# Expert fills one by one in one PSUM bank; preparation, turned rows and logarithm in the bank of C; a new order on ScalarE

## What was changed

Bank 7 now holds expert fills alone, and the down product counts as two fills, one for each half of the slots, each evacuated by itself. The preparation (z and bc), the turned rows of the next slots and the logarithm move to bank 6, that of C: the preparation goes after the second weighing (hc_done at 4 st + 3) and before C's third copy, the turned rows after the third weighing, and the logarithm after the fourth. ScalarE evacuates the preparation at k = 3, ahead of its decay, the turned rows at k = 4, the first down half at k = 6 followed by the logarithm, and the second at k = 7, after C's first copy, which now waits for dt_n. The stores of dt and dtx are issued later on the DMA queue, GpSimd's dtx product moves from k = 3 to k = 5 and its second scatter from k = 5 to k = 6. The tile zl in SBUF is gone; dt_n reads the logarithm from PSUM.

```diff
@@ -148,7 +148,6 @@
...
         ze = sb("ze", [P, KD, Q])
-        zl = sb("zl", [P, KD, Q])
         bcv = sb("bcv", [2 * N, Q])
@@ -166,8 +165,10 @@
...
         map_ps = bank[:, 4, 0:E * LPE]
-        z_ps = m_ps[:, 0, :]
-        bc_ps = m_ps[0:2 * N, 1, 0:Q]
+        z_ps = bank[:, 6, 0:KD * Q]
+        bc_ps = bank[0:2 * N, 6, KD * Q:(KD + 1) * Q]
+        zl_ps = bank[:, 6, KD * Q:2 * KD * Q].rearrange("p (k t) -> p k t", k=KD)
+        turn_ps = bank[:, 6, :].rearrange("p (k s) -> p k s", s=SL)
@@ -220,6 +221,8 @@
...
         evac_done = sem("evac_done")
+        xgt_filled = sem("xgt_filled")
+        xgt_done = sem("xgt_done")
         c_ready = sem("c_ready")
@@ -243,7 +246,8 @@
...
-        FZ, FD, FT, FS = HC // 2, HC // 2 + 1, HC // 2 + 2, HC // 2 + 3
+        FD = HC // 2
+        FS = FD + SJ
@@ -438,12 +442,13 @@
...
                         sp.dma_start(xnt[:, bo, gh, :], src).then_inc(xnt_in, 16)
-                    store_dt(NG + 1 + st, seq1 % 2, q1)
-                    store_dtx(NG + 1 + st, seq1 % 2, q1)
                     next_b(0)
...
                         next_dtx(0)
+                    store_dt(NG + 1 + st, seq1 % 2, q1)
+                    if last:
                         next_dtx(1)
+                    store_dtx(NG + 1 + st, seq1 % 2, q1)
                     next_c(1)
@@ -454,19 +459,19 @@
...
                     if s == SPE - 1:
-                        sp.wait_ge(fill_done, st * FS + HC // 2 - 1 + 2)
+                        sp.wait_ge(fill_done, st * FS + FD)
                         settle(sp)
...
                     next_c(0)
-                    sp.wait_ge(evac_done, st * FS + FZ + 3)
+                    sp.wait_ge(bcv_done, NG + 2 + st + 1)
                     settle(sp)
...
                     if s == SPE - 1:
-                        sp.wait_ge(fill_done, st * FS + FD + 2)
+                        sp.wait_ge(fill_done, (st + 1) * FS)
                         settle(sp)
@@ -581,8 +586,8 @@
             def turn_slots(buf):
...
                     for j in range(SJ):
-                        mm = turn(m_ps[:, kk, j * P:(j + 1) * P], xg[:, buf, j, kk * P:(kk + 1) * P], True)
-                mm.then_inc(fill_done, 1)
+                        mm = turn(turn_ps[:, kk, j * P:(j + 1) * P], xg[:, buf, j, kk * P:(kk + 1) * P], True)
+                mm.then_inc(xgt_filled, 1)
...
             def sum_states(th):
@@ -604,7 +609,7 @@
...
             pe.wait_ge(map_ready, 1)
-            pe.wait_ge(bcv_done, NG + 2)
+            pe.wait_ge(dt_done, NG + 3)
             pe.wait_ge(xg_in, 16 * SJ)
@@ -617,12 +622,13 @@
...
                     def free(f):
...
-                        pe.wait_ge(evac_done, st * FS + f + 2)
+                        pe.wait_ge(evac_done, st * FS + f + 1)
                         settle(pe)
...
                     def moe_up(f):
...
                             pe.wait_ge(w1_in, 16 * (e + 1))
+                            pe.wait_ge(xgt_done, st + 1)
                         free(f)
@@ -631,16 +637,15 @@
...
-                    def moe_down():
-                        pe.wait_ge(w2_in, 16 * (e + 1))
-                        free(FD)
-                        for j in range(SJ):
-                            for c in range(HC):
-                                pe.matmul(m_ps[:, j, :], ht[:, c, j * P:(j + 1) * P], w2_sb[:, c, :],
-                                          start=(c == 0), stop=False)
-                            mm = pe.matmul(m_ps[:, j, :], ones3[:], b2_p[:, bass.ds(e * D, D)],
-                                           start=False, stop=True)
-                        mm.then_inc(fill_done, 1)
+                    def moe_down(j):
+                        if j == 0:
+                            pe.wait_ge(w2_in, 16 * (e + 1))
+                        free(FD + j)
+                        for c in range(HC):
+                            pe.matmul(m_ps[:, j, :], ht[:, c, j * P:(j + 1) * P], w2_sb[:, c, :],
+                                      start=(c == 0), stop=False)
+                        pe.matmul(m_ps[:, j, :], ones3[:], b2_p[:, bass.ds(e * D, D)],
+                                  start=False, stop=True).then_inc(fill_done, 1)
...
                     def quad(i):
@@ -649,9 +654,10 @@
                     def prepare():
...
                         pe.wait_ge(xnt_in, 16 * (hf + 2 + ng // 2))
-                        free(FZ)
+                        pe.wait_ge(hc_done, st * 4 + 3)
+                        settle(pe)
                         prep_z(par, q)
-                        prep_bc(par, q).then_inc(fill_done, 1)
+                        prep_bc(par, q).then_inc(prep_filled, 1)
...
                     def y_turned(th):
@@ -666,21 +672,23 @@
...
                     moe_up(2)
+                    if ng == 0:
+                        y_turned(0)
+                    prepare()
                     moe_up(3)
                     if ng == 0:
-                        y_turned(0)
+                        skip(0)
                     quad(1)
-                    prepare()
+                    pe.wait_ge(xg_in, 16 * SJ * (st + 2))
+                    pe.wait_ge(hc_done, st * 4 + 4)
+                    turn_slots((s + 1) % 2)
                     if ng == 0:
-                        skip(0)
                         y_turned(1)
-                    moe_down()
+                    moe_down(0)
                     quad(2)
...
                         skip(1)
-                    pe.wait_ge(xg_in, 16 * SJ * (st + 2))
-                    free(FT)
-                    turn_slots((s + 1) % 2)
+                    moe_down(1)
                     quad(3)
@@ -758,7 +766,7 @@
...
             def log_part(p):
                 act.wait_ge(ze_done, p + 1)
-                act.activation(zl[:], ze[:], ACT.Ln, bias=1.0).then_inc(l_done, 1)
+                act.activation(zl_ps, ze[:], ACT.Ln, bias=1.0).then_inc(l_done, 1)
@@ -775,9 +783,10 @@
...
-            def slots_in(value):
-                act.wait_ge(fill_done, value)
-                act.activation(xgt[:].rearrange("p k s -> p (k s)"), bank[:, 7, :], ACT.Copy).then_inc(evac_done, 1)
+            def slots_in(turned):
+                act.wait_ge(xgt_filled, turned)
+                act.activation(xgt[:], turn_ps, ACT.Copy).then_inc(xgt_done, 1)
+                act.wait_ge(xgt_done, turned)
...
             def y_down(th, value):
@@ -792,9 +801,9 @@
...
                 decay(k, k)
+            slots_in(1)
             act.wait_ge(c_in[1], 16 * R)
             act.activation(c_ps, c_sb[:, 1, 0:HALF], ACT.Copy).then_inc(c_ready, 1)
-            slots_in(1)
@@ -806,7 +815,7 @@
...
                     def filled(f):
...
-                        act.wait_ge(fill_done, st * FS + f + 2)
+                        act.wait_ge(fill_done, st * FS + f + 1)
                         settle(act)
...
                     def up_out(f):
@@ -818,23 +827,24 @@
...
                     def prep_out():
-                        filled(FZ)
-                        evac_z(p)
-                        evac_bc(p).then_inc(evac_done, 1)
...
-                    def down_out():
-                        act.wait_ge(o_scattered, 16 * SJ * (st + 1))
-                        act.wait_ge(gate_ready, st + 2)
-                        filled(FD)
-                        for j in range(SJ):
-                            ins = act.activation(o_sb[:, s % 2, j, :], m_ps[:, j, :], ACT.Copy, scale=gate[:, j:j + 1])
-                        ins.then_inc(evac_done, 1)
+                        act.wait_ge(prep_filled, p + 1)
+                        evac_z(p).then_inc(v_done, 1)
+                        evac_bc(p).then_inc(bcv_done, 1)
+                        act.wait_ge(bcv_done, p + 1)
...
+                    def down_out(j):
+                        if j == 0:
+                            act.wait_ge(o_scattered, 16 * SJ * (st + 1))
+                            act.wait_ge(gate_ready, st + 2)
+                        filled(FD + j)
+                        act.activation(o_sb[:, s % 2, j, :], m_ps[:, j, :], ACT.Copy,
+                                       scale=gate[:, j:j + 1]).then_inc(evac_done, 1)
...
                     def c_copy(i):
...
                             act.wait_ge(c_in[1], 16 * R * (st + 2))
-                            act.wait_ge(hc_done, 4 * st + 5)
+                            act.wait_ge(dt_done, p + 2)
                         else:
@@ -870,6 +880,9 @@
...
                         tng, tgh = ts % HPB, ts // HPB % 2
+                        if k == 3:
+                            prep_out()
+                            c_copy(2)
                         if tng == 0 and tk < GPP:
@@ -880,34 +893,33 @@
...
                         if k == 1:
                             up_out(1)
+                            if ng == 0:
+                                y_down(0, 4 * st + 1 + NSUM0)
                         if k == 2:
                             up_out(2)
-                            c_copy(2)
```

(24 more changed lines are left out.)

## What the kernel has to compute

```python
xn = layernorm(x)
# state space: dt, b and c from xn
dt = softplus(xn @ dt_w.T + dt_b);  A = -exp(log_A)
b = xn @ B_w.T + B_b;               c = xn @ C_w.T + C_b
h[t] = exp(A * dt[t]) * h[t-1] + (dt[t] * xn[t]) * b[t]
y[t] = sum_n(h[t] * c[t]) + D_skip * xn[t]
# experts: each token goes to its two best, up to cap rows for each expert
h_e = relu(rows_e @ w1[e] + b1[e]);  out_e = h_e @ w2[e] + b2[e]
y_moe[token] = sum_k gate[token, k] * out[expert_k, slot_k]
return x + y + y_moe
```

## Baseline

| | before |
|---|---|
| time, median of 3 | 4293.46 us (4292.68 to 4299.51) |
| time of the profiled execution | 4296.45 us |
| its span | 4294.8 us |
| VectorE (DVE) busy | 3802.4 us, 89% |
| GpSimd (POOL) busy | 3295.6 us, 77% |
| TensorE (PE) busy | 3274.5 us, 76% |
| ScalarE (ACT) busy | 2523.5 us, 59% |
| granted TensorE clock, mean | 0.959 |
| DMA, mean | 150 GB/s |

### Profiler output for the unedited kernel

How to read it: one execution, slowest core, us unless ns; L and a number is a source line. 1 busy time by engine, 2 the same in 40 slices (tenths; PEclk the granted TensorE clock), 3 DMA queues, 4 the chain that set the end, 5 groups by cost and what they waited for, 6 DMA issues and landing times.

```text
span 4294.8 us, 70066 instructions
## 1 busy us (share of the span) xinstructions
PE 3274.5 (76%) x16292; PEld 2115.6 (49%) x16292; DVE 3802.4 (89%) x2503; ACT 2523.5 (59%) x4779; POOL 3295.6 (77%) x1730
## 2 busy tenths in 40 slices
PE   6787777777777777777777777777777777777776
PEld 3375445444544445444544445445544454545453
DVE  8797998889898989989888988889888988888987
ACT  2313666656666666656665666656666666666665
POOL 3004888888888888888888888888888888888886
PEclk8898999999999999999999999999999999999999
DMA  7964555465656655565656655565656655575566
GB/s 238 342 113 112 146 147 138 123 160 141 150 142 160 151 141 133 132 161 141 150 141 160 149 137 132 129 162 149 144 147 153 153 129 129 135 170 139 147 148 146
DMA packets 382796, 646.25 MB, mean 150 GB/s; under 512 B 86719, under 2 KB 258883, under 8 KB 382083
## 3 DMA queue, kind: packets, MB, share of 16 engines
q1 hardware_dynamic: 289462, 539.06, 46.1%
q0 software_dynamic: 67776, 85.24, 12.7%
q10 hardware_dynamic: 25104, 16.91, 1.7%
HBM read 515.69 MB, written 142.80 MB: 153 GB/s over the span
## 4 chain that ended last, share of the span: by engine, by line
PE 38%; issue 19%; ACT 11%; DVE 10%; SPq 9%; DMA 6%; POOL 4%; ACTq 1%; DVEq 1%; POOLq 0%
PE bank L639 16%; PE bank L630 12%; SPq L335 6%; DVE h L1210 5%; ACT ht L816 4%; DMA dt<-dt_rows 3%; SPq L323 3%; PE bank L578 3%; PE bank L538 3%; DVE hc L1199 2%; POOL u L1015 2%; DMA w_sb<-w 2%; PE bank L545 1%; POOL out_rows L975 1%; ACT bank L843 1%
## 5 line engine op out<-in xcount | busy, mean ns | idle before, releaser
L1015 POOL TENSOR_TENSOR u<-dtx,b_sb 128x1024 f32<-128x1024 f32 x1024 | 2482.3, 2433 | 363.0 <-DVE h L1210 321.0
L1210 DVE TENSOR_TENSOR_SCAN h<-bank,u 128x1024 f32<-128x1024 f32 x1024 | 2298.1, 2272 | 40.7 <-ACT bank L776 21.9
L630 PE MATMUL bank<-xgt,w_sb 128*128 128x256 f32 x4096 | 1084.4, 411 | 689.8 <-ACT ht L816 491.6
L776 ACT ACTIVATE bank<-dt,a_neg 128x1024 f32<-128x1024 f32 x1026 | 1146.0, 1117 | 616.8 <-DVE h L1210 480.0
L630 PEld LDWEIGHTS bank<-xgt,w_sb 128*128 128x128 f32 x4096 | 783.7, 201 | 1117.2 <-issue 1020.5
L1199 DVE TENSOR_TENSOR hc<-h,bank 128x2048 f32<-128x2048 f32 x514 | 1161.7, 2260 | 44.7 <-ACT bank L843 42.5
L639 PE MATMUL bank<-w_sb,ht 128*128 128x256 f32 x4096 | 946.5, 384 | 116.6 <-ACT bcv L745 116.6
L639 PEld LDWEIGHTS bank<-w_sb,ht 128*128 128x128 f32 x4096 | 757.2, 190 | 244.9 <-issue 137.0
L816 ACT ACTIVATE ht<-bank,b_sb 128x256 f32<-128x256 f32 x1024 | 424.0, 464 | 222.7 <-PE bank L630 209.3
L590 PE MATMUL bank<-hc,rsum 128*32 128x512 f32 x4112 | 551.8, 609 | 1.9 <-DVE hc L1199 1.9
L975 POOL DMA_INDIRECT out_rows<-o_sb,sidx x258 | 415.6, 1611 | 57.2 <-issue 39.2
(11 more groups left out here) (111 smaller groups left out, 1868.8 us busy)
## 6 DMA issues: line engine op xcount, KB each, us to landing
b_sb<-bc_rows SPq DMA_DIRECT2D x1032, 128.0 KB
c_sb<-bc_rows SPq DMA_DIRECT2D x1032, 128.0 KB
dt<-dt_rows SPq DMA_DIRECT2D x528, 128.0 KB
dtx<-dtx_rows SPq DMA_DIRECT2D x528, 128.0 KB
w_sb<-w SPq DMA_DIRECT2D x18, 1024.0 KB, 11.4
dt_rows<-dt_n SPq DMA_DIRECT2D x137, 128.0 KB
dtx_rows<-dtx_n SPq DMA_DIRECT2D x137, 128.0 KB
out_rows<-y_sb POOLq DMA_DIRECT2D x34, 512.0 KB
```

The lines of the kernel that those rows point to most:

```text
L630: mm = pe.matmul(m_ps[:, c, :], w1_sb[:, kk, ch * P:(ch + 1) * P], xgt[:, kk, :], start=(kk == 0), stop=(kk == KD - 1))
L776: act.activation(a_ps[k % 2], dt[:, k % GPP, :], ACT.Exp, scale=a_neg[:, col:col + 1]).then_inc(a_ready, 1)
L1015: pool.tensor_tensor(u[:, k % UB, :], dtx[:, gp, :], b_sb[:, j, :], ALU.mult).then_inc(u_ready, 1)
L1210: dve.tensor_tensor_scan(h[:, k, :], a_ps[k % 2], u[:, k % UB, :], 0.0, ALU.mult, ALU.add).then_inc(scan_done, 1)
```

## Expected

The 128-step loop was taken as bound by VectorE and its waits, nearly all for ScalarE's logarithm. From 4293 us, minus 181 (plain steps) and 146 (y steps), plus 64 (late preparation), it forecast 4030 us, range 3975 to 4105.

## Measured

The kernel now needs 6.0% less time.

| | before | after |
|---|---|---|
| time, median of 4 | 4293.07 us | 4036.4 us (4031.56 to 4037.21) |
| ratio to before | 1 | 0.9398 (0.9382 to 0.9415) |
| span of the profiled execution | 4294.8 us | 4029.9 us |
| DVE busy | 3802.4 us, 89% | 3729.1 us, 93% |
| ACT busy | 2523.5 us, 59% | 2528.4 us, 63% |

The account below looks back on a forecast made before the run.

Parts of the forecast that it names:

- The plain steps, 181 us: End of 96 plain steps: VectorE's 1.89 us wait for ScalarE's logarithm ahead of the dt product goes, saving 181 us.
- the y steps, 146 us: In the 32 steps that turn y: VectorE's 4.57 us wait for the logarithm goes, saving 146 us.
- A plain step has room for the preparation between two copies of C: After the second weighing: preparation and copy take an estimated 3.9 us against two scans of 4.46 us, so they fit.
- A charge of 64 us: In the 32 y steps the preparation between two C copies won't fit; 2 us charged in each, 64 us added.
- "Nearly all" of VectorE's idle time ahead of dt_n: Loop, 1000 to 4000 us: nearly all VectorE idle time, 249.3 us in 98 steps, is ahead of dt_n, for the logarithm.
- dt_n itself was taken as unchanged: One dt product per step, busy 81.4 us from 1000 to 4000 us; the sum has no term for its duration changing.
- "The cause is an order, not a load.": At a step's end the logarithm queues behind the down product's evacuation, idle 3.24 us for both halves; ScalarE's work is light.
- The strongest way to be slower: Preparation late in every step: VectorE waits some 3 us for C, not 2.6 for the logarithm; near 4345 us; slower 0.04.

## Afterwards

### Why the prediction was right in its sum, and where its terms missed

The prediction was 4030 us (3975 to 4105); the kernel took 4036.4 us against 4293.07 us. The main cause is the one it named: ScalarE computed the logarithm of the softplus behind the whole down product, and VectorE waited for it at the end of every step. Moving that one line in the kernel before gave 170 us (4283 to 4113 us), and putting it last in the changed kernel, with its tile in SBUF in both versions, cost 286 us (4089 to 4374 us), part of it behind a late load. That the sum came within 7 us is luck: several of its terms were off, and they cancel.

- **The plain steps, 181 us, and the y steps, 146 us, of wait for the logarithm.** Right. The prediction had all of VectorE's waits for the logarithm go. In the loop they were 320.6 us before and are 2.9 us after, 318 us less where 327 were forecast.
- **A plain step has room for the preparation between two copies of C.** Right. From 1900 to 2170 us the changed kernel's VectorE has no gap in a plain step except where a load of dt was late (3.44 and 4.11 us).
- **A charge of 64 us for the preparation missing its place where y is turned.** Right in its cause, too large in its size. Ahead of the third weighing of these steps, which needs the copy of C behind the preparation, VectorE waits 1.81 us in one and 1.43 us in another; by its timeline that is 41.3 us in 27 steps, where it was 5.9 us before, so 35 us were added and not 64.
- **No term for the loads of dt.** Missed; this is the largest error of the sum. In every fourth step, the last before dt changes, the second dt tile stands in the transfer queue behind dtx and B, which wait for GpSimd, and ScalarE waits about 6 us for it before it can form the decay exp(A dt). C's copy is behind that decay, and VectorE loses 3.44 or 4.11 us: 115.5 us in 31 steps, none before. Two things exposed it. VectorE no longer waits for the logarithm, so the decay starts 3.4 to 6.2 us after dt_n and not 0.5 to 2.6 us. And the change moved C's first copy from ahead of that decay to behind it, without which VectorE would hardly have paid: with the logarithm moved early and the copy still ahead, in a kernel of 4113 us, the decay started 2.9 to 5.4 us after dt_n and not one of these waits was there. With the copy behind it and the transfers in their old order, a kernel of 4100 us had 84 us of them. How much the new order of transfers adds stays open. With the second dt tile loaded earlier, VectorE's wait for C fell from 169.9 to 86.3 us and the kernel gained another 0.7%; the rest moved to other loads.
- **"Nearly all" of VectorE's idle time ahead of dt_n.** Too strong: it was 249.3 of the 310.7 us that its three groups stood idle between 1000 and 4000 us. The 42.5 us of waits for C in the kernel before mostly went too, which is why C's wait grew by no more than 127 us in all (42.5 to 169.9).
- **dt_n itself was taken as unchanged.** Missed. It fell from 114.7 to 54.9 us in all, because its logarithm is now read from PSUM. With it in SBUF again and all else equal, it was busy 120.4 us and the kernel took 64 us more. This gain of 60 us and the 63 us by which C's wait grew beyond the charge (127 against 64) cancel.
- **"The cause is an order, not a load."** Too strong. With order and memory of the logarithm alone, and preparation and turned rows still in bank 7, the kernel before came to 0.9572 of its time and not to 0.9398. Those 0.0174, 75 us, need the rest of the change: without it VectorE waits 229.0 us for C, with it 169.9 us. About 97 us of the 229.0 come from the chain of bank 7, and the changed kernel has no wait left at those places. Dividing the down product is about 24 us of it (0.9455 undivided against 0.9398); the other moves were not taken apart, so how much each of them brings stays open.
- **The strongest way to be slower**, the preparation missing its place in every step at 4345 us, did not occur: no plain step between 1900 and 2170 us has a gap there.

### What to carry to other kernels

When the pacing engine waits at one place for a small operation, look at what stands ahead of that operation on its own engine; one moved line can be worth more than a new buffer. Then expect the next bounds to show: here a chain through one PSUM bank, a late load that an urgent copy had been put behind, and an operation of two SBUF inputs that GpSimd's work holds up. When an operation is moved to a later place in an engine's order, look at what it then stands behind, waits for loads included.

### What the runs showed of the hardware

A VectorE operation on 128x256 with both inputs in SBUF took 0.39 to 0.43 us in nearly every case in which GpSimd was not in a product of two SBUF tiles, and 3.50 or 3.71 us behind a pair of them (5.26 us at most, anywhere in a run): with both inputs of dt_n in SBUF, one that started at 2059.01 us ended 0.29 us after GpSimd's pair of products, which had begun before it. It was held over both products of the pair and not only the one under way. With one input in PSUM the same operation took 0.395 to 0.428 us in all 138 cases, and the scans and weighings, each with one input in PSUM, kept their 2.25 to 2.29 us beside the same products.

The Trainium skill, SBUF — State Buffer, "Who interferes with whom", says that a VectorE instruction with two SBUF inputs contends with a GpSimd instruction that reads SBUF, and one with at most one SBUF input, outside the two-port performance modes, does not. The traces agree: 831 ns against 398 ns on average for dt_n.

The DMA engines' mean busy share reached 1.05 for 8 us at 235 GB/s, in a kernel whose mean is 160 GB/s; the mean of the whole kernel hides the stretch in which dt and dtx are both exchanged.
